# Expert products with the weights as the stationary operand, and the last two groups returned by 16-bit one-hot products

## The chip, the cores and the metric

The kernel runs on one core of a Trainium2 chip. Its time is the device time of one execution, in microseconds; the median of three runs of the kernel before is 168.27 (166.8 to 169.01). Five engines work side by side, each on its own instruction list, and wait for each other by semaphores: TensorE (PE in the rows, with PEld for its weight loads), VectorE (DVE), ScalarE (ACT), GpSimd (POOL), and SyncE (SP), which starts plain transfers. GpSimd starts the indirect ones.

## The reference

One transformer layer over 1024 tokens of width 256, in fp32: a modulated layer norm and causal attention, then a mixture of experts. The second half is what the change touches most:

```
h = layernorm(x) * (1 + cb) + sb
topk_idx, topk_w = gate(h)                 # 32 experts, 4 of them for each token
slot = position of the pair within its expert, dropped from CAP = 64 on
buf[e, slot] = h of the token              # 32 x 64 rows of 256
hh = silu(buf @ w1[e]) * (buf @ w3[e])     # w1, w3: 256 x 128 each
ob = hh @ w2[e]                            # 128 x 256
y[token] = sum over its 4 ranks of topk_w * ob[e, slot]
x = x + gb * (y + silu(h @ shared_gate) * (h @ shared_up) @ shared_down)
```

(The reference's capacity comes from 256 tokens, so 64 slots an expert; 1024 tokens make 2048 slots and many dropped pairs.)

## The kernel before, in words

Each engine's list is written out by hand; the order on an engine is the order of the code, and nothing overtakes. Attention and routing fill the first 92 us. Then the experts run in 8 groups of 4 experts, 256 slots each; a pair is two experts, so 128 slots, one per partition (PAIRS = 16).

*Before the experts.* TensorE's list begins with `fold_qk`, `mod_rows(1)`, `turn_h(0)`, `turn_h(1)`, `fold_vo`, `project_q(0)` (L1493 on). `project_q(0)` waits for ScalarE's and VectorE's copies of the turned tiles (`xn_evac`, `xn1_evac`); the latter stands on VectorE behind `moments(2, xin)`.

*Gathering.* GpSimd starts one indirect transfer for each pair (L497), which fetches 128 token rows into `slot_in`. Fourteen of them (groups 0 to 6) are started before anything else; those of group 7 follow the first two transfers that give results back.

*One group g on TensorE* (L1599 to L1674), in this order: `expert_up(g, 0)`, `turn_hid(g-1)`, `turn_slots(g+1)`, `expert_up(g, 1)`, `expert_down(g-1)`.
- `turn_slots` (L1610) transposes the 256 gathered rows; ScalarE evicts half k = 0 (L738) and VectorE half k = 1 (L1147) to `slotT`, with the modulation applied.
- `expert_up` (L1626) has the slots stationary: `slotT[:, k, 64 slots]` is the 128x64 stationary operand, and the 256 columns of w1 and w3 of one expert move. Two experts of a pair write the two halves of the partitions (`CAP * side`). A part r is 4 products and a group 8. Each fp32 product shows as two records, so a part is "x8" in a row and a group 16.
- ScalarE's `silu` (L757) waits for both parts of `expert_up(g)`, VectorE's product `expert_hid` (L1162) for that.
- `turn_hid` (L1639) transposes the result, ScalarE copies it (`hid_evac`, L745), and `expert_down` (L1648) multiplies with w2. VectorE's `expert_evac` (L1173) scales it to `ob`, and GpSimd scatters each pair to `results` in DRAM (L506).

*VectorE around group 0* runs `slot_evac(1)`, `shared_add(1)` (L1054, which waits for `shared_down(1)` on TensorE), then `expert_hid(0)`.

*The return.* Pairs 0 to 12 (BACK = 13) go by the indirect scatter; SyncE waits for all of these, loads the four rows of each token back (`yin`, eight tiles of 512 KB), and they are added: on VectorE for tiles 0, 1, 2, 3 and 6 (L1236, L1243 to L1248), on TensorE by products with the identity (L1698) for tiles 4, 5 and three ranks of 7. Pairs 13, 14 and 15 don't go through DRAM: each result is split in three 16-bit parts (ScalarE copies, VectorE subtracts), and TensorE multiplies them with one-hot maps, 3 products a tile for pair 13 (L1679) and 6 a tile for pairs 14 and 15 (L1685). The maps are made by VectorE between the groups (L1180, L1186), 24 of them. VectorE adds the sums (L1254) into `base`, and SyncE stores a tile when it is done.

## Time and profile before

| | us |
|---|---|
| median of 3 runs | 168.27 (166.8 to 169.01) |
| the profiled execution | 167.82 |
| its span, first to last instruction | 166.1 |
| TensorE busy | 144.3 (87%) |
| VectorE busy | 112.7 (68%) |
| ScalarE busy | 64.8 (39%) |
| GpSimd busy | 48.4 (29%) |
| mean granted TensorE clock | 0.965 of 2.4 GHz |

Start from the chain of work that ended last: it says which engine or wait sets each stretch. Then see in the timeline what the engines do there. TensorE's busy time tells when products are under way, not how fast; for that one takes the distance between the starts of neighbouring records. A wait whose releaser reads "remote" or "another core or an unknown queue" is one that no recorded instruction ended at that moment; the program has one core, so these are waits whose cause the profile doesn't name.

### The profile page before, as it was taken

Reading aid. Unit: us, or ns where it says so; the run is one execution under the profiler, and the core shown is the slowest. Engines: PE = TensorE matmul, PEld = TensorE weight load, DVE = VectorE, ACT = ScalarE, POOL = GpSimd, SP = SyncE. Lnnn points to the kernel's source line nnn. Section 1 sums busy time; section 2 is a strip of 40 time slices with the busy share of each in tenths; the row PEclk is TensorE's granted clock in tenths of the full one; section 3 lists DMA queues with packets and bytes.
Section 4 is the critical chain, followed back from the end, with each engine's and each line's share of the span. In section 5 each row is a group of like instructions: output and inputs, shape, how many; then the busy total and the mean of one; then the engine's idle time right before and its main releaser. Section 6 shows DMA issues by size and latency. Waiting matters only on the chain.

```text
span 166.1 us, 2755 instructions
## 1 busy us (share of the span) xinstructions
PE 144.3 (87%) x919; PEld 105.5 (64%) x919; DVE 112.7 (68%) x394; ACT 64.8 (39%) x172; POOL 48.4 (29%) x71
## 2 busy tenths in 40 slices
PE   7887999999999999999999998208994989699970
PEld 7753658676577676988887884105662655378850
DVE  2778997879977587898599240015673958376994
ACT  3343841772534467679697110002322241320000
POOL 7400006199030000030000677740373737300000
PEclk9999999999999999999999999855999999999998
DMA  4999999999999992020030244340022111169943
GB/s 123 324 363 360 419 410 377 348 348 348 349 349 348 348 353 81 4 72 0 0 111 0 54 122 112 102 111 4 0 74 74 36 43 47 51 202 377 407 157 126
DMA packets 22080, 31.28 MB, mean 188 GB/s; under 512 B 2065, under 2 KB 18231, under 8 KB 22066
## 3 DMA queue, kind: packets, MB, share of 16 engines
q1 hardware_dynamic: 20642, 27.71, 48.8%
q0 software_dynamic: 1424, 3.39, 7.4%
q8 instruction: 7, 0.11, 0.3%
q14 instruction: 7, 0.06, 0.1%
HBM read 23.65 MB, written 8.13 MB: 191 GB/s over the span
## 4 chain that ended last, share of the span: by engine, by line
PE 60%; DVE 16%; another core or an unknown queue 11%; issue 6%; DMA 3%; ACT 2%; SPq 1%; DVEq 0%
PE bank L1435 7%; PE score_pair L1292 6%; PE bank L1292 6%; PE score_pair L1487 5%; PE score_pair L1413 5%; PE score_pair L1409 5%; PE bank L1626 5%; PE bank L1487 3%; PE bank L1648 3%; DMA w_sb<-in_L_wmod_dram 3%; PE score_pair L1610 3%; PE bank L1422 2%; PE score_pair L1435 2%; PE score_pair L1639 2%
## 5 line engine op out<-in xcount | busy, mean ns | idle before, releaser
L1626 PE MATMUL bank<-w_sb,arena 128*64 128x256 f32 x128 | 18.0, 403 | 1.3 <-issue 1.3
L497 POOL DMA_INDIRECT arena<-token_rows,gather_idx x16 | 16.0, 1002 | 10.3 <-DVE gather_idx L1037 5.8
L506 POOL DMA_INDIRECT results<-arena,res_idx x11 | 11.0, 999 | 16.9 <-DVE arena L1173 14.5
L1639 PE MATMUL score_pair<-ident,h2T 128*128 128x128 f32 x16 | 3.7, 318 | 11.6 <-DVE h2T L1162 11.5
L1435 PE MATMUL bank<-arena 128*128 128x256 f32 x56 | 13.7, 381 | 0.0
L1626 PEld LDWEIGHTS bank<-w_sb,arena 128*64 128x64 f32 x128 | 8.7, 141 | 7.2 <-issue 4.7
L470 POOL TENSOR_TENSOR base<-aT,mod 128x256 f32<-128x256 f32 x8 | 5.9, 732 | 23.6 <-DVE aT L850 18.9
L1435 PEld LDWEIGHTS bank<-arena 128*128 128x128 f32 x56 | 10.2, 190 | 1.8 <-issue 0.5
L1639 PEld LDWEIGHTS score_pair<-ident,h2T 128*128 128x128 f32 x16 | 1.7, 149 | 14.9 <-DVE h2T L1162 13.8
L590 ACT ACTIVATE prob<-score_pair,nmax 128x128 f32<-128x128 f32 (+7 forms) x8 | 5.9, 742 | 11.6 <-DVE nmax L921 11.6
L1413 PE MATMUL score_pair<-arena 128*128 128x512 f32 (+3 forms) x24 | 10.1, 504 | 0.0
L1409 PE MATMUL score_pair<-arena 128*128 128x512 f32 (+3 forms) x24 | 9.8, 490 | 0.0
L1162 DVE TENSOR_TENSOR h2T<-h2T,bank 128x256 f32<-128x256 f32 x8 | 3.3, 418 | 8.5 <-ACT h2T L757 5.1
L1648 PE MATMUL bank<-w_sb,prob 128*64 128x256 f32 x64 | 8.9, 403 | 0.0
L745 ACT COPY prob<-score_pair 128x256 f32<-128x256 f32 x8 | 3.0, 372 | 15.2 <-PE score_pair L1639 14.2
L738 ACT ACTIVATE arena<-score_pair,modc 128x256 f32<-128x256 f32 x8 | 4.5, 564 | 11.1 <-PE score_pair L1610 6.3
L757 ACT ACTIVATE h2T<-bank 128x256 f32<-128x256 f32 x8 | 3.1, 384 | 14.5 <-remote 11.7
L485 POOL DMA_INDIRECT first_row<-results,first_idx x1 | 1.2, 1246 | 23.6 <-DVE rows L947 23.6
L626 ACT ACTIVATE h2T<-bank,modc 128x128 f32<-128x128 f32 x16 | 6.3, 449 | 3.9 <-PE bank L1443 3.9
L1147 DVE TENSOR_SCALAR arena<-score_pair,modc 128x256 f32<-128x256 f32 x8 | 4.3, 542 | 5.1 <-remote 4.5
L1292 PE MATMUL bank<-arena 128*128 128x256 f32 x32 | 7.5, 382 | 0.0
L920 DVE TENSOR_REDUCE bmax<-score_pair 128x1 f32<-128x128 f32 (+7 forms) x8 | 6.0, 751 | 1.9 <-PE score_pair L1413 1.9
(219 smaller groups left out, 350.4 us busy)
## 6 DMA issues: line engine op xcount, KB each, us to landing
w_sb<-in_L_ffn_w_dram SPq DMA_DIRECT2D x12, 1024.0 KB, 11.7
results<-prob SPq DMA_DIRECT2D x1, 4096.0 KB, 17.7
w_sb<-results SPq DMA_DIRECT2D x6, 512.0 KB, 7.6
token_rows<-rows SPq DMA_DIRECT2D x8, 144.0 KB
xin<-in_L_attn_x_dram SPq DMA_DIRECT2D x4, 256.0 KB, 5.9
w_sb<-in_L_wmod_dram SPq DMA_DIRECT2D x1, 1024.0 KB, 8.7
out_dram<-base SPq DMA_DIRECT2D x8, 128.0 KB, 1.8
w_sb<-in_L_attn_qkv_dram SPq DMA_DIRECT2D x1, 768.0 KB, 6.7
```

The lines of the kernel that those rows point to most:

```text
L497: nc.gpsimd.indirect_dma_start(out=slot_in[:, r, :], out_offset=None, in_=rows_d, in_offset=bass.IndirectOffsetOnAxis(ap=gather_idx[:, r:r ...
L506: nc.gpsimd.indirect_dma_start(out=results_d, out_offset=bass.IndirectOffsetOnAxis(ap=res_idx[:, r:r + 1], axis=0), in_=ob[g % 4][:, (r % ...
L626: last = a.activation(h2T[:, k, P * i:P * i + P], ring_bank(f"x{i}")[:, P * k:P * k + P], ACT.Identity, bias=modc[:, 1, k:k + 1], scale=mo ...
L920: chain(v.tensor_reduce(bmax[:, i:i + 1], score_pair[i % 2][:, 0:n], AX_X, ALU.max))
L1292: last = t.matmul(dst, lhsT, rhs, start=(n == 0), stop=(n == len(terms) - 1))
L1409: t.matmul(dst[:, 0:w], qT[:, 0, P * i:P * i + P], xnT[:, 0, 512 * b:512 * b + w], start=True, stop=False)
L1413: last = t.matmul(dst[:, 0:w], qT[:, 1, P * i:P * i + P], xnT[:, 1, 512 * b:512 * b + w], start=False, stop=True)
L1435: last = t.matmul(PV_BANK[i][:, 0:H], probT[:, i % 2, j, :], vo[:, j, :], start=(j == 0), stop=(j == i))
L1487: last = t.matmul(SH_BANK[key][:, 256 * c:256 * c + 256], w[:, k, P * ft:P * ft + P], h2T[:, k, 512 * half + 256 * c:512 * half + 256 * c ...
L1626: last = t.matmul(bank[4 + g % 2][CAP * side:CAP * side + CAP, 2 * F * r:2 * F * r + 2 * F], slotT[:, k, CAP * e:CAP * e + CAP], w13_sb[:, ...
L1639: last = t.transpose(bank[2 + g % 2][:, P * r:P * r + P], hid[:, g % 2, r, :], ident[:, :])
L1648: last = t.matmul(bank[6 + g % 2][CAP * side:CAP * side + CAP, H * r:H * r + H], hidT[:, g % 2, r, CAP * side:CAP * side + CAP], w2_sb[:, ...
```

## The change

The change has five parts.
1. `expert_up` has the weights stationary (128x128: one of w1, w3, one k, one expert), and the 64 slots of an expert move. The result is already turned (hidden unit on the partition), so `turn_hid` and `hid_evac` go, and `expert_hid` writes `hidT` directly.
2. The evictions of `slotT` are ScalarE's alone from group 2 on, two instructions a group; groups 0 and 1 are shared as before (ON_BOTH).
3. Pair 12 is returned by one-hot products too (BACK = 12): 32 maps, and 12 products a tile for pairs 12 to 15. The products are ordered by 16-bit part: first tiles 0 to 4, then tiles 5 to 7.
4. The ranks of tiles 4 to 7 are added on TensorE, 16 products with the identity, and those of tiles 0 to 3 on VectorE.
5. Ahead of the experts: half of `fold_vo` stands before `turn_h(0)`, and `xn1_evac` between the two steps of `moments(2, xin)`.

```diff
-    BACK = PAIRS - 3
+    BACK = PAIRS - 4
...
-        act_h = h2T[:, 0, 0:512].rearrange("p (b r f) -> p b r f", b=2, r=2)
-        hid = h2T[:, 0, 512:1024].rearrange("p (b r f) -> p b r f", b=2, r=2)
-        hidT = prob[:, 1, 0:512].rearrange("p (b r s) -> p b r s", b=2, r=2)
+        act_h = h2T[:, 0, 0:512].rearrange("p (b e s) -> p b e s", b=2, e=4)
+        hidT = prob[:, 1, 0:512].rearrange("p (b e s) -> p b e s", b=2, e=4)
...
-        back_first = w13_sb[:, 16].rearrange("p w k f -> p (w k f)").bitcast(BF16).rearrange("p (t q) -> p t q", t=NT)
-        first_back, last_back = ob[BACK // 2 % 4][:, H:2 * H], ob[3]
+        back_first = slot_flat[:, 0:1024].bitcast(BF16).rearrange("p (r t q) -> p r t q", r=2, t=NT)
+        first_back, last_back = ob[2], ob[3]
...
-        SUM_ORDER = [0, 1, 2, 3, 6, 4, 5, 7]
-        STORE_ORDER = [0, 1, 2, 3, 4, 6, 5, 7]
-        ON_DVE = (0, 1, 2, 3, 6)
-        SUM_BANK = [bank[b] for b in (2, 4, 3, 5, 7, 1, 6, 0)]
+        ON_DVE = (0, 1, 2, 3)
+        ON_BOTH = 2
+        MAPS = (0, 6, 13, 20, 26, 30, 32)
+        SUM_BANK = [bank[b] for b in (2, 3, 4, 5, 6, 7, 0, 1)]
...
+        up_bank = lambda g: bank[4 + g % 2][:, :].rearrange("p (e w s) -> p e w s", e=4, w=2)
...
             def slot_evac(g):
                 act.wait_ge(slotT_mm, g + 1)
-                a.activation(slotT[:, 0, 256 * g:256 * g + 256], bank[0][:, 0:256], ACT.Identity,
-                             bias=modc[:, 1, 0:1], scale=modc[:, 0, 0:1]).then_inc(slotT_act, 1)
-
-            def hid_evac(g):
-                act.wait_ge(hidT_mm, g + 1)
-                if g >= 2:
-                    act.wait_ge(down_mm, g - 1)
-                a.copy(hidT[:, g % 2], bank[2 + g % 2][:, 0:256].rearrange("p (r s) -> p r s", r=2))\
-                 .then_inc(hidT_done, 1)
+                for k in range(1 if g < ON_BOTH else KT):
+                    last = a.activation(slotT[:, k, 256 * g:256 * g + 256], bank[k][:, 0:256], ACT.Identity,
+                                        bias=modc[:, 1, k:k + 1], scale=modc[:, 0, k:k + 1])
+                last.then_inc(slotT_act, 1)
 
             slot_evac(0)
             for g in range(EGROUPS):
-                if g >= 1:
-                    hid_evac(g - 1)
                 if g + 1 < EGROUPS:
                     slot_evac(g + 1)
                 act.wait_ge(up_mm, g + 1)
                 if g >= 2:
                     act.wait_ge(hid_done, g - 1)
-                a.activation(act_h[:, g % 2], bank[4 + g % 2][:, :].rearrange("p (r w f) -> p r w f", r=2, w=2)[:, :, 0, :],
-                             ACT.Silu).then_inc(silu_done, 1)
-            act.wait_ge(ob_done, BACK + 1)
+                a.activation(act_h[:, g % 2], up_bank(g)[:, :, 0, :], ACT.Silu).then_inc(silu_done, 1)
+            act.wait_ge(ob_done, PAIRS - 2)
             a.copy(first_parts[:, 0], first_back).then_inc(first_parted, 1)
-            hid_evac(EGROUPS - 1)
+            act.wait_ge(ob_done, PAIRS)
+            a.copy(last_parts[:, 0], last_back).then_inc(last_parted, 1)
...
                     step(v.bn_stats(st[:, i, :], src[:, i, :]))
+                if between:
+                    between()
...
-            moments(2, xin)
-            xn1_evac()
+            moments(2, xin, xn1_evac)
...
-                    dve.wait_ge(hidT_mm, g - 1)
-                v.tensor_tensor(hid[:, g % 2], act_h[:, g % 2],
-                                bank[4 + g % 2][:, :].rearrange("p (r w f) -> p r w f", r=2, w=2)[:, :, 1, :],
-                                ALU.mult).then_inc(hid_done, 1)
+                    dve.wait_ge(down_mm, g - 1)
+                v.tensor_tensor(hidT[:, g % 2], act_h[:, g % 2], up_bank(g)[:, :, 1, :], ALU.mult).then_inc(hid_done, 1)
...
+            def back_maps(first, end):
+
+                for n in range(first, end):
+                    r, i = n % 2, n // 2 % NT
+                    to = back if n < 2 * NT else back_first
+                    pair = (PAIRS - 2 if n < 2 * NT else BACK) + r
+                    v.tensor_scalar(to[:, r, i, :], count_f[:, :], float(P * i), slot_token[:, pair:pair + 1],
+                                    ALU.add, ALU.is_equal).then_inc(back_done, 1)
...
             for g in range(EGROUPS - 1):
-                slot_evac(g + 1)
+                if g + 1 < ON_BOTH:
+                    slot_evac(g + 1)
                 if g == 0:
                     shared_add(1)
                 expert_hid(g)
...
                    expert_evac(g - 1)
-                if 1 <= g < 5:
-                    back_map(2 * g - 2)
-                    back_map(2 * g - 1)
-                elif g >= 5:
-                    for i in range(4 * g - 20, 4 * g - 16):
-                        back_map_first(i)
+                    back_maps(MAPS[g - 1], MAPS[g])
+            expert_hid(EGROUPS - 1)
             scores_of_slots(EGROUPS - 1)
             expert_evac(EGROUPS - 2)
-            expert_hid(EGROUPS - 1)
+            shared_add(3)
+            expert_evac(EGROUPS - 1)
             first_rest_of(1)
-            first_rest_of(2)
-            expert_evac(EGROUPS - 1)
-            shared_add(3)
             last_rest_of(1)
             shared_add(2)
+            first_rest_of(2)
             last_rest_of(2)
             dve.wait_ge(base_done, NB)
             dve.wait_ge(scale_done, 1)
...
             def add_ranks(i):

                 dve.wait_ge(y_loaded[i], 16)
+                chain(v.tensor_tensor(yin[i][:, 0:2 * H], yin[i][:, 0:2 * H], yin[i][:, 2 * H:4 * H], ALU.add))
+                chain(v.tensor_tensor(yin[i][:, 0:H], yin[i][:, 0:H], yin[i][:, H:2 * H], ALU.add))
...
+            def add_sums(i):
+
+                dve.wait_ge(sum_mm, i + 1)
...
+            for i in ON_DVE:
+                add_ranks(i)
+                add_sums(i)
+            for i in range(len(ON_DVE), NT):
+                add_sums(i)
...
             mod_rows(1)
+            fold_vo(0)
             turn_h(0)
             turn_h(1)
-            fold_vo()
+            fold_vo(1)
             project_q(0)
...
-                for k in range(KT):
-                    for side in range(2):
-                        e = 4 * g + 2 * r + side
-                        last = t.matmul(bank[4 + g % 2][CAP * side:CAP * side + CAP, 2 * F * r:2 * F * r + 2 * F],
-                                        slotT[:, k, CAP * e:CAP * e + CAP], w13_sb[:, e, :, k, :],
-                                        start=(k == 0), stop=(k == KT - 1))
+                for e in (2 * r, 2 * r + 1):
+                    for what in range(2):
+                        slots = slice(CAP * (4 * g + e), CAP * (4 * g + e) + CAP)
+                        last = product(up_bank(g)[:, e, what, :], [(w13_sb[:, 4 * g + e, what, k, :], slotT[:, k, slots])
+                                                                   for k in range(KT)])
...
-            def turn_hid(g):
+            def expert_down(g):
                 pe.wait_ge(hid_done, g + 1)
-                if g >= 2:
-                    pe.wait_ge(hidT_done, g - 1)
-                elif g == 0:
-                    pe.wait_ge(base_done, 2)
-                for r in range(2):
-                    last = t.transpose(bank[2 + g % 2][:, P * r:P * r + P], hid[:, g % 2, r, :], ident[:, :])
-                last.then_inc(hidT_mm, 1)
-
-            def expert_down(g):
-                pe.wait_ge(hidT_done, g + 1)
                 if g >= 2:
                     pe.wait_ge(ob_done, 2 * g - 2)
                 for r in range(2):
                     for side in range(2):
                         last = t.matmul(bank[6 + g % 2][CAP * side:CAP * side + CAP, H * r:H * r + H],
-                                        hidT[:, g % 2, r, CAP * side:CAP * side + CAP],
+                                        hidT[:, g % 2, 2 * r + side, :],
...
             last_g = EGROUPS - 1
-            turn_hid(last_g - 1)
             expert_up(last_g, 0)
+            expert_up(last_g, 1)
             expert_down(last_g - 1)
-            expert_up(last_g, 1)
-            shared_down(3, (0,))
-            turn_hid(last_g)
-            shared_down(3, (1,))
+            shared_down(3)
             expert_down(last_g)
             shared_down(2)
...
+            def return_first(tiles, m):
+
+                pe.wait_ge(*((first_parted, m + 1) if m < 2 else (first_rest, 2)))
+                for i in tiles:
+                    if m == 0 and i == 5:
+                        pe.wait_ge(ob_done, PAIRS)
+                    if m == 0 and i == 6:
+                        pe.wait_ge(base_done, NB)
+                    for r in range(2):
+                        t.matmul(SUM_BANK[i][:, 0:H], back_first[:, r, i, :], first_parts[:, m, H * r:H * r + H],
+                                 start=(m == 0 and r == 0), stop=False)
+
+            def return_last(tiles, m):
+
+                pe.wait_ge(*((last_parted, m + 1) if m < 2 else (last_rest, 2)))
+                for i in tiles:
+                    for r in range(2):
+                        done = m == 2 and r == 1 and i in ON_DVE
                         last = t.matmul(SUM_BANK[i][:, 0:H], back[:, r, i, :], last_parts[:, m, H * r:H * r + H],
+                                        start=False, stop=done)
+                    if done:
+                        last.then_inc(sum_mm, 1)
+
...
-            for i in (0, 1, 3, 2, 6):
-                return_first(i)
-            for i in (0, 1, 2, 3, 6, 4):
-                return_last(i)
-            for i in (5, 7):
-                return_first(i)
-                return_last(i)
-            add_ranks(4)
-            add_ranks(5)
-            add_ranks(7, 1)
+            pe.wait_ge(back_done, 4 * NT)
+            pe.wait_ge(base_done, 2)
+            early, late = range(5), range(5, NT)
+            return_first(early, 0)
+            return_last(early, 0)
+            return_first(early, 1)
+            return_last(early, 1)
+            return_first(early, 2)
+            return_last(early, 2)
+            for m in range(3):
+                return_first(late, m)
+                return_last(late, m)
+            for i in range(len(ON_DVE), NT):
+                add_ranks(i)
```

TensorE's list in one group of the loop (g = 5; w_sb holds the experts' weights, arena `slotT` and the gathered rows, prob `hidT`). Before:

```order
L1626 MATMUL bank<-w_sb,arena 64x256 [waits hid_done,slotT_dve,slotT_act]
L1626 MATMUL bank<-w_sb,arena 64x256 x3
L1639 MATMUL score_pair<-ident,h2T 128x128 [waits hidT_done,hid_done]
L1639 MATMUL score_pair<-ident,h2T 128x128
L1610 MATMUL score_pair<-ident,arena 128x128 [waits slotT_dve,slotT_act,gathered6]
L1610 MATMUL score_pair<-ident,arena 128x128 x3
L1626 MATMUL bank<-w_sb,arena 64x256 x4
L1648 MATMUL bank<-w_sb,prob 64x256 [waits ob_done,hidT_done]
L1648 MATMUL bank<-w_sb,prob 64x256 x3
```

The same group in the changed kernel (L1246 is the helper `product`, which `expert_up` calls now; L1565 is `turn_slots`, L1592 `expert_down`):

```order
L1246 MATMUL bank<-arena,w_sb 128x64 [waits hid_done,slotT_dve,slotT_act]
L1246 MATMUL bank<-arena,w_sb 128x64 x7
L1565 MATMUL score_pair<-ident,arena 128x128 [waits slotT_dve,slotT_act,gathered6]
L1565 MATMUL score_pair<-ident,arena 128x128 x3
L1246 MATMUL bank<-arena,w_sb 128x64 x8
L1592 MATMUL bank<-w_sb,prob 64x256 [waits ob_done,hid_done]
L1592 MATMUL bank<-w_sb,prob 64x256 x3
```

Eight products of 256 moving columns became sixteen of 64, and the two transposes, with the wait for `hid_done` that stood in the middle of the group, are gone; that wait is now ahead of `expert_down`, the last piece.

The end of TensorE's list, from the last `shared_down` on, before (L1679 pair 13, L1685 pairs 14 and 15, L1698 the identity products; without waits):

```order
L1292 MATMUL score_pair<-shd_sb,aT 128x256 x4
L1679 MATMUL score_pair<-xin,w_sb 128x256 x3
L1679 MATMUL bank<-xin,w_sb 128x256 x6
...
L1685 MATMUL bank<-h2T,xin 128x256 x18
L1679 MATMUL score_pair<-xin,w_sb 128x256 x3
L1685 MATMUL score_pair<-h2T,xin 128x256 x6
L1679 MATMUL score_pair<-xin,w_sb 128x256 x3
L1685 MATMUL score_pair<-h2T,xin 128x256 x6
L1698 MATMUL bank<-w_sb,ident 128x256 x4
L1698 MATMUL score_pair<-w_sb,ident 128x256 x7
```

And in the changed kernel, its last ten rows (L1624 is pairs 12 and 13, L1633 pairs 14 and 15, L1646 the identity):

```order
L1624 MATMUL bank<-xin,arena 128x256 x2
L1624 MATMUL score_pair<-xin,arena 128x256 x4
L1633 MATMUL bank<-h2T,xin 128x256 x2
L1633 MATMUL score_pair<-h2T,xin 128x256 x4
L1624 MATMUL bank<-xin,arena 128x256 x2
L1624 MATMUL score_pair<-xin,arena 128x256 x4
L1633 MATMUL bank<-h2T,xin 128x256 x2
L1633 MATMUL score_pair<-h2T,xin 128x256 x4
L1646 MATMUL bank<-w_sb,ident 128x256 x8
L1646 MATMUL score_pair<-w_sb,ident 128x256 x8
```

The identity products grew from 11 to 16, and the one-hot ones from 72 to 96.

## Rows read from the trace of the kernel before

**Rows 1.** Busy time, clock, transfers of three stretches: first stall, groups, return.

```profile
core 0: us, PE busy (x) PEld busy (x) DVE busy (x) ACT busy (x) POOL busy (x), PEclk, DMA share, GB/s
97.75:112.54 14.79, 6.29 (x41) 3.74 (x40) 2.76 (x6) 1.51 (x3) 9.60 (x10) 0.81 0.43 110
112.54:146.43 33.89, 29.50 (x217) 18.04 (x217) 20.78 (x73) 9.64 (x23) 15.01 (x15) 0.93 0.13 41
146.43:163.85 17.42, 14.56 (x103) 12.44 (x102) 15.46 (x31) 1.24 (x2) 0.00 (x0) 1.00 0.79 285
```

**Rows 2.** Chain that ended last, expert stretch: start us, us, what.

```profile
99.09 4.46 another core or an unknown queue
...
104.12 7.32 another core or an unknown queue
...
118.66 0.44 PE score_pair L1610 x4
...
120.11 0.86 PE bank L1648 x8
120.98 0.86 PE bank L1626 x8
...
123.21 3.96 issue
...
133.12 1.46 another core or an unknown queue
...
138.84 4.36 another core or an unknown queue
...
146.43 1.92 PE score_pair L1292 x8
```

**Rows 3.** Timeline of the first stall: start us, us, engine line op [idle before <-releaser].

```profile
100.84 1.08 PE L1626 MATMUL bank<-w_sb,arena 128*64 128x256 f32 x8
...
101.85 1.13 PE L1292 MATMUL score_pair<-shd_sb,aT 128*128 128x256 f32 x4
...
107.88 0.38 ACT L757 ACTIVATE h2T<-bank 128x256 f32<-128x256 f32 x1 [3.74 <-remote]
...
111.47 0.69 DVE L1054 TENSOR_TENSOR base<-score_pair,base 128x512 f32<-128x512 f32 x1 [7.35 <-remote]
112.07 0.41 DVE L1162 TENSOR_TENSOR h2T<-h2T,bank 128x256 f32<-128x256 f32 x1
```

**Rows 4.** Timeline of a later stall, around group 3.

```profile
122.58 1.08 PE L1626 MATMUL bank<-w_sb,arena 128*64 128x256 f32 x8
...
126.75 0.38 ACT L757 ACTIVATE h2T<-bank 128x256 f32<-128x256 f32 x1 [3.02 <-remote]
```

**Rows 5.** Waits: engine line waited for: us in total, times, longest us.

```profile
ACT h2T L757 <- remote: 11.7, 4, 4.0
...
ACT h2T L757 <- PE bank L1626: 2.7, 4, 1.4
```

**Rows 6.** The chain, fp32 products with 32 columns and with one column moving.

```profile
28.39 1.77 PE score_pair L1292 x16
...
53.46 1.26 PE bank L1292 x12
```

**Rows 7.** The page, part 5: ScalarE's eviction of `slotT`.

```profile
L738 ACT ACTIVATE arena<-score_pair,modc 128x256 f32<-128x256 f32 x8 | 4.5, 564 | 11.1 <-PE score_pair L1610 6.3
```

**Rows 8.** The chain: fp32 products of 256 columns, and 16-bit ones.

```profile
96.18 1.74 PE bank L1292 x8
...
151.00 0.67 PE bank L1685 x6
```

**Rows 9.** Timeline: SyncE's first load of `results`.

```profile
145.05 0.32 SPq L419 DMA_DIRECT2D w_sb<-results  x1
```

**Rows 10.** Timeline: `turn_h(0)`, just ahead of `fold_vo`.

```profile
16.36 0.66 PE L1363 MATMUL bank<-ident,rows 128*128 128x128 f32 x4 [1.15 <-ACT rows L567]
```

**Rows 11.** The chain: `fold_vo`.

```profile
17.62 1.73 PE bank L1292 x8
```

More of the change, by code:

```diff
@@ L218, in adaln_attention_moe @@
         y_loaded = [sem(f"y_loaded{i}") for i in range(NT)]
-        y_rest_loaded = {i: sem(f"y_rest_loaded{i}") for i in (0, NT - 1)}
+        y_rest_loaded = sem("y_rest_loaded")
         y_last_loaded = sem("y_last_loaded")
@@ L419, in _ @@
                     sp.dma_start(yin[i][:, 0:2 * H], results_rows[:, i, 0:2 * H]).then_inc(y_loaded[i], 16)
-                    end = 4 * H if i == 0 else 3 * H
-                    sp.dma_start(yin[i][:, 2 * H:end], results_rows[:, i, 2 * H:end]).then_inc(y_rest_loaded[i], 16)
+                    sp.dma_start(yin[i][:, 2 * H:3 * H], results_rows[:, i, 2 * H:3 * H]).then_inc(y_rest_loaded, 16)
             sp.dma_start(yin[NT - 1][:, 3 * H:], results_rows[:, NT - 1, 3 * H:]).then_inc(y_last_loaded, 16)
-            for n, i in enumerate(STORE_ORDER):
-                store(sp, n, i)
+            for i in range(NT):
+                store(sp, i)
             sp.wait_ge(out_stored, 16 * NT)
@@ L792, in _, with moments @@
             v.tensor_copy(silu_c[:, :, :], cc[:, 1, :].unsqueeze(2).to_broadcast([P, KT, P])).then_inc(silu_c_done, 1)
-            def moments(n, src):
+            def moments(n, src, between=None):
                 which, first, count = RSQRT[n]
@@ L1251, in add_sums @@
-            def add_sums(i):
-                dve.wait_ge(sum_mm, SUM_ORDER.index(i) + 1)
-                last = v.scalar_tensor_tensor(out=base[:, i, :], in0=SUM_BANK[i][:, 0:H], scalar=scale2[:, i:i + 1],
-                                              in1=base[:, i, :], op0=ALU.mult, op1=ALU.add)
-                if i in ON_DVE:
-                    chain(last)
-                else:
-                    last.then_inc(final_done, 1)
-            add_sums(0)
-            add_sums(1)
-            add_rank(0, 0)
@@ L1328, in fold_qk, with fold_vo @@
                 last.then_inc(wqk_mm, 1)
-            def fold_vo():
-                pe.wait_ge(ring_drained, ring["wT2"] + 1)
-                pe.wait_ge(wo_loaded, 16)
-                for k in range(KT):
-                    last = product(bank[6][:, H * k:H * k + H], [(wT[:, 2, j, k, :], wo_sb[:, j, :])
-                                                                 for j in range(KT)])
-                last.then_inc(wvo_mm, 1)
+            def fold_vo(k):
+                if k == 0:
+                    pe.wait_ge(ring_drained, ring["wT2"] + 1)
+                    pe.wait_ge(wo_loaded, 16)
+                last = product(bank[6][:, H * k:H * k + H], [(wT[:, 2, j, k, :], wo_sb[:, j, :]) for j in range(KT)])
+                if k == KT - 1:
+                    last.then_inc(wvo_mm, 1)
             def turn_gate():
@@ L1603, in turn_slots @@
                     pe.wait_ge(slotT_act, g)
-                    pe.wait_ge(slotT_dve, g)
+                    pe.wait_ge(slotT_dve, min(g, ON_BOTH))
                 else:
@@ L1656, in _ @@
                 expert_up(g, 0)
-                if g >= 1:
-                    turn_hid(g - 1)
                 turn_slots(g + 1)
```

75 lines of the change are left out of this document (11 added, 64 removed).

## The prediction, made before the changed kernel ran

> **What bounds the kernel now.** The page gives TensorE the largest busy share of all engines, which doesn't say what sets the time, so I read it stretch by stretch. I cut the part that the change touches in three [rows 1]: a first stall (97.75 to 112.54), the other expert groups (112.54 to 146.43, which is the end of the last `expert_down`; call it T), and the return (146.43 to 163.85, VectorE's last addition). In the first, TensorE is busy for 6.3 of 14.8 us; in the second for 29.5 of 33.9.
>
> The chain of waits shows what fills the rest [rows 2]. Between TensorE's steps stand pieces that no recorded instruction explains: 4.46 and 7.32 us in the first stretch, 3.96, 1.46 and 4.36 (9.8 together) in the second. The timeline shows what they are [rows 3]. TensorE's part `expert_up(0, 1)` begins at 100.84 and is over at 101.92, but ScalarE, which waits only for it, starts at 107.88. `shared_down` is over at 102.98, and VectorE, which waits for that, starts at 111.47; only then comes `expert_hid(0)` at 112.07, on which TensorE's `turn_hid(0)` depends. Later the same: over at 123.66, answered at 126.75 [rows 4]. I call these late answers. Not every one is late: of the eight waits for `silu`, four were released by TensorE's product and four by something unnamed [rows 5]. Once an answer arrives, work runs on densely. So the expert stretch is set by TensorE's own 24.1 us of work (33.9 - 9.8) and by late answers that its order doesn't cover. GpSimd's indirect transfers are under way in these stretches (9.6 and 15.0 us of issuing, [rows 1]), and in the last, which has none, TensorE and VectorE run almost without a gap, clock at 1.00.
>
> **The expert products.** Before, a part is 8 records of 256 columns, two halves of the array at once, in 0.86 us [rows 2], so 1.72 a group. After, a group is 16 products, so 32 records, each with a new 128x128 fp32 weight and 64 columns to move. No row has 64 columns. The nearest: 12 records with 32 columns took 1.26 us, 0.105 each; 16 records with one column took 1.77 us, 0.111 each [rows 6]. One column costs no less than 32, so it is the weight that sets the pace, and 64 columns (a quarter of the 0.217 that a full-array record of 256 takes, 1.74 / 8 [rows 8], so 0.054) fit beneath it. I take 0.11: 3.5 us a group, 1.8 more than before. Bounds: 0.105 if all is hidden, 0.165 if weight and columns add up. On this the Trainium skill speaks against the change ("TensorE: Matmul & The Clock Gate", Part 3, what overlaps and what doesn't): a weight load overlaps a running matmul only where it goes to another row group, and here all use all rows. By that rule the sum would be 0.165 a record, 5.3 us a group. The rows with one and with 32 columns speak for overlap; it stays a rival.
>
> **What goes.** The two transposes, ScalarE's copy, and the place where they stood. Before, from the end of `expert_up(g, 1)` to `turn_hid(g)` TensorE had `expert_down` (0.86) and a part (0.86) to do, 1.7 us, of which `silu` and `expert_hid` take 0.38 + 0.41 and their starts 0.1: some 0.8 us of cover for a late answer. After, between the same part and `expert_down(g)` stand 0.86 + 1.75 + 0.44 + 1.75 = 4.8 us, so 3.9 of cover. The late answers of [rows 4] (3.1 us) and the last two pieces of [rows 2] fit in that. The last group has `expert_down(6)` and `shared_down(3)` in between, 2.6 us, cover 1.7. The evictions of `slotT` have 0.56 us twice on ScalarE [rows 7] where they had one beside VectorE's; TensorE has 1.75 + 0.86 = 2.6 us to do meanwhile, so 1.4 of cover. VectorE loses six evictions and gains eight maps; between groups it is less than two thirds busy [rows 1], and TensorE now takes longer, so that is hidden.
>
> **T.** The order ahead of `expert_hid(0)` on VectorE is as before, so I leave it at 112.07: the first stall stays, and in it TensorE can now do groups 0 and 1's `expert_up` and `turn_slots(2)` whole. What it still has from 112.54: six groups of `expert_up`, 21.0; eight `expert_down` at 0.86 [rows 2], 6.9; five `turn_slots` at 0.44 [rows 2], 2.2; `shared_down(3)`, 1.7. Together 31.8. The clock: 0.93 in this stretch, so 0.07 x 33.9 = 2.4 us are lost, which I keep. Late answers that outlast the cover: 0.7, of a possible 0 to 3. That is 34.9 against 33.9: T moves by **+1.0**.
>
> **The return.** Before, T to the end takes 17.4, with VectorE busy for 15.5 [rows 1]: it is the bound. After, VectorE has about 28 instructions there instead of 31, at 0.50 each 14 us. But TensorE has, from T: `shared_down(2)` 1.9 [rows 2]; 96 one-hot products instead of 72, at 0.67 / 6 = 0.112 [rows 8], 10.7; 16 identity products, so 32 records at 0.217 [rows 8], 6.9. Then one addition of 0.5. That is 20.0, so TensorE is the bound and the return takes **+2.6**. Its waits for parts of the results are covered: VectorE finishes them some 4.5 us after T (four subtractions or additions of 0.69 and two evictions), and TensorE needs the last at T + 7. The loads of `results` start at 145.05 [rows 9], after the scatter of pair 12, which goes now; they cannot start later against T than before, and tile 4 is wanted at T + 12.6. So I cost the dropped scatter at nothing: the identity products hide it, and it would be worth at most the 1 to 2 us by which loads come earlier if the loads were the bound.
>
> **Ahead of attention.** Half of `fold_vo` (1.73 / 2 = 0.87, [rows 11]) moves into a gap of 1.15 us [rows 10]. VectorE's later steps slip by about as much as the eviction that now goes first. Between 0 and 0.87 I take half: **-0.4**.
>
> **The sum:** +1.0 + 2.6 - 0.4 = +3.2 us on the profiled 167.82, so **171.0**. The median shown is 168.27, 0.45 above the profiled execution; against it this is +1.6%. A measurement of this kernel can tell about 2% from no change, so 164.9 to 171.6 counts as the same. With the bounds of the terms this case spans 169 to 173; chance 0.48, some three fifths of it below 171.6.
>
> **Rivals.**
> - *The answers come on time* (0.25). For it: before the first product with a 64-column stationary operand, answers came on time under the same transfers, and those products give up half of their share. Against it: nothing in the rows ties lateness to that form. Then TensorE works through: `shared_down` over at 102.98 + 1.8 for two longer groups = 104.8; then 7 x 3.5 + 6 x 0.44 + 8 x 0.86 + 1.7 = 35.7, T = 140.5, 5.9 earlier. Total 167.82 - 5.9 + 2.6 - 0.4 = **164.1**, faster.
> - *The answers come late in part* (0.12), the first stall being shorter by half: about **167.5**.
> - *The new evictions uncover* (0.12): late answers to `turn_slots` as long as the 3.1 us of [rows 4] outlast the cover of 1.4 by 1.7. Three such give 5.1: **175 to 176**. It decides from a lateness of 1.4 us on.
> - *Weight and columns add up* (0.03): 0.054 x 32 = 1.7 a group, six groups, 10.4 more: **181**.
>
> **Chances and range.** Faster: the first rival's cases below 164.9 and a few of the second, 0.25. Same: 0.4, from the forecast's lower part and the second rival. Slower: 0.35. The range of 163 to 174 takes in the first rival, the second and the forecast; the rest of the last two is left out.
>
> **What would show it.** Records of `expert_up` 0.11 apart; no wait of TensorE inside groups 2 to 6; `expert_hid(0)` again near 112; T near 147.5; in the return VectorE waiting for TensorE before its last four additions, and SyncE's loads landing before TensorE wants them. I would be wrong if T comes near 140 (the late answers went with the form of the products), or if the one-hot products wait for their parts.

## The result: 203.1 us, 22% slower, and the profile after

The changed kernel takes 203.12 us (median of 10 runs, 202.3 to 204.66) against 167.26 (165.05 to 170.4) for the kernel before. The ratio is 1.223, 95% interval 1.217 to 1.229. (Some executions of a kernel are a few per cent slower at a lower clock; each ratio here and below compares the fast executions of both kernels alone, so it isn't the quotient of the medians.) Forecast were 171.0 and a range of 163 to 174. The profiled execution took 204.23, its span is 202.5.

The page first: busy time, and the row of the granted clock (span in 40 slices).

```profile
PE 192.0 (95%) x1065; PEld 155.0 (77%) x1065; DVE 109.5 (54%) x391; ACT 65.4 (32%) x170; POOL 47.5 (23%) x70
...
PEclk9999999999999999999995555555555555589999
...
L1246 PE MATMUL bank<-arena,w_sb 128*128 128x64 f32 x256 | 54.1, 402 | 3.7 <-issue 3.7
```

TensorE is busy 95% of the span and waits for almost nothing. Yet for 14 slices of 5.06 us, 71 us, its clock reads 5 tenths: the lower of its two levels, 1.2 GHz.

The same three stretches as in [rows 1] (columns as there):

```profile
97.75:113.94 16.19, 12.26 (x75) 10.92 (x74) 2.70 (x6) 1.75 (x4) 10.00 (x10) 0.79 0.40 102
113.94:180.50 66.56, 66.56 (x300) 56.40 (x299) 19.38 (x75) 9.19 (x20) 14.09 (x14) 0.51 0.18 63
180.50:200.34 19.84, 19.32 (x137) 16.77 (x136) 13.78 (x27) 1.83 (x3) 0.00 (x0) 1.00 0.31 111
```

Nearly all of the loss stands in the middle one: 66.56 us where there were 33.89, so 32.7 of the 36.4 us by which the span grew. TensorE is busy in every microsecond of it, at a mean clock of 0.51. The chain that ended last shows it at the size of a group (start us, us, what):

```profile
99.78 1.97 PE bank L1246 x16
...
102.20 1.73 PE bank L1246 x16
...
104.85 3.68 issue
108.53 3.65 PE bank L1246 x16
...
113.66 3.31 PE bank L1246 x16
116.97 1.91 PE bank L1592 x8
118.87 3.61 PE bank L1246 x16
122.48 0.85 PE score_pair L1565 x4
...
176.16 3.33 PE score_pair L1246 x8
179.49 1.01 PE bank L1592 x8
180.50 1.92 PE score_pair L1246 x8
```

The pause at 104.85 is put down to "issue", but what TensorE needs next is the evicted `slotT` of group 1. Its transposes are over at 102.20 by the record, and ScalarE starts their eviction (L735) only at 107.84: a late answer of the kind that the prediction describes, and TensorE resumes 0.13 us after that eviction. Sixteen records of `expert_up` take 1.73 to 1.97 us ahead of the pause, and 3.31 to 3.65 behind it; `expert_down` (L1592) takes 1.91 instead of 1.01, `turn_slots` (L1565) 0.85 instead of 0.44. The clock by the microsecond shows when (TensorE alone: busy time, records, clock, transfers):

```profile
106.00:107.00 1.00, 0.00 (x0) 1.00 0.53 148
107.00:108.00 1.00, 0.00 (x0) 0.65 0.27 69
108.00:109.00 1.00, 0.47 (x3) 0.50 0.65 138
...
117.00:118.00 1.00, 1.00 (x6) 0.50 0.00 0
...
178.00:179.00 1.00, 1.00 (x4) 0.52 1.04 426
179.00:180.00 1.00, 1.00 (x9) 1.00 1.01 414
```

It falls in the pause, as it does in the kernel before:

```profile
106.00:107.00 1.00, 0.00 (x0) 0.90 0.19 60
...
116.00:117.00 1.00, 1.00 (x6) 0.50 0.00 0
117.00:118.00 1.00, 1.00 (x12) 0.98 0.00 0
```

There it falls in the microsecond after 106 and is back at 117, 4.5 us after TensorE has resumed at 112.5. After the change it comes back only at 179. What runs just then is `shared_down(3)` behind `expert_down(6)`, from 174.26 on: 256 columns a record, for longer than in any group before it.

### The profile page after: what moved, and what is told of

Its sections match the earlier page's. It is cut to its first block, busy times and chain, and to the rows that moved or that the text cites. A ratio compares the mean times of both kernels' runs of the same rounds, so it can differ in the third digit from the quotient of the medians.

```text
span 202.5 us, 3023 instructions
## 1 busy us (share of the span) xinstructions
PE 192.0 (95%) x1065; PEld 155.0 (77%) x1065; DVE 109.5 (54%) x391; ACT 65.4 (32%) x170; POOL 47.5 (23%) x70
## 4 chain that ended last, share of the span: by engine, by line
PE 84%; DVE 6%; issue 4%; DMA 3%; ACT 1%; SPq 1%; DVEq 0%
PE bank L1246 30%; PE score_pair L1246 7%; PE bank L1592 7%; PE bank L1389 5%; PE score_pair L1441 4%; PE score_pair L1367 4%; PE score_pair L1363 4%; PE score_pair L1565 3%; DMA w_sb<-in_L_wmod_dram 3%; PE bank L1441 3%; PE bank L1376 2%; PE score_pair L1646 2%; PE bank L1646 2%; PE score_pair L1389 2%; PE bank L1624 1%
## 5 line engine op out<-in xcount | busy, mean ns | idle before, releaser
L1246 PEld LDWEIGHTS bank<-arena,w_sb 128*128 128x128 f32 x256 | 52.8, 314 | 9.0 <-issue 9.0
L1246 PE MATMUL bank<-arena,w_sb 128*128 128x64 f32 x256 | 54.1, 402 | 3.7 <-issue 3.7
L1150 DVE TENSOR_TENSOR prob<-h2T,bank 128x256 f32<-128x256 f32 x8 | 3.4, 420 | 38.4 <-ACT h2T L746 38.4
L735 ACT ACTIVATE arena<-score_pair,modc 128x256 f32<-128x256 f32 x14 | 7.3, 561 | 43.7 <-PE score_pair L1565 35.4
L1592 PE MATMUL bank<-w_sb,prob 128*64 128x256 f32 x64 | 14.9, 616 | 0.0
L1592 PEld LDWEIGHTS bank<-w_sb,prob 128*64 128x64 f32 x64 | 5.9, 208 | 3.9 <-issue 3.0
L1565 PE MATMUL score_pair<-ident,arena 128*128 128x128 f32 x32 | 7.9, 387 | 0.2 <-issue 0.2
L1159 DVE SCALAR_TENSOR_TENSOR arena<-bank,slot_score,mod 128x256 f32<-128x256 f32 x12 | 5.2, 479 | 4.9 <-PE bank L1592 4.9
L1246 PE MATMUL score_pair<-arena,w_sb 128*128 128x512 f32 x16 | 7.3, 597 | 0.3 <-issue 0.3
L1246 PE MATMUL bank<-arena 128*128 128x256 f32 x32 | 7.5, 382 | 0.0
L1246 PE MATMUL score_pair<-shd_sb,aT 128*128 128x256 f32 x24 | 7.5, 460 | 0.0
L1259 PE MATMUL score_pair<-ones_bf 128*128 128x128 bf16 x72 | 6.0, 266 | 1.1 <-POOL ones_bf L426 1.1
```

The lines of the kernel that those rows point to most:

```text
L735: last = a.activation(slotT[:, k, 256 * g:256 * g + 256], bank[k][:, 0:256], ACT.Identity, bias=modc[:, 1, k:k + 1], scale=modc[:, 0, k:k ...
L1246: last = t.matmul(dst, lhsT, rhs, start=(n == 0), stop=(n == len(terms) - 1))
L1565: last = t.transpose(bank[k][:, P * r:P * r + P], slot_in[:, 2 * g + r, P * k:P * k + P], ident[:, :])
L1592: last = t.matmul(bank[6 + g % 2][CAP * side:CAP * side + CAP, H * r:H * r + H], hidT[:, g % 2, 2 * r + side, :], w2_sb[:, 4 * g + 2 * r + ...
```

## The experiments

**Theory A**: the clock falls in the pause, and groups whose expert products move 64 columns don't bring it back. **Theory B**: something else of the change holds the clock down or slows TensorE (the number of weight loads, the return, the evictions), or the pause is the cause by itself. Later came **C** (other work of this stretch keeps the clock down) and **D** (64 columns lose a clock won back). The kernel before, run beside each of the three batches, had medians of 167.8, 167.34 and 166.5.

### 1. Each slot moved twice

```diff
-  last = product(up_bank(g)[:, e, what, :], [(w13_sb[...], slotT[:, k, slots]) ...])
+  times = 1 if (e, what) == (3, 1) else 2
+  at = CAP * (2 * e + what)
+  last = product(bank[4 + g % 2][:, at:at + CAP * times],
+                 [(w13_sb[...], slotT[:, k, slots].unsqueeze(1).to_broadcast([P, times, CAP])) ...])
```

The spare 64 columns fall on a place that the next product overwrites.

> The changed kernel, but each expert product moves the 64 slots of its expert twice (128 columns; the second 64 results are overwritten by the next product). Same number of products and weight loads, same waits. In the changed kernel the granted clock fell at 107.3 us, in a pause of 3.7 us, and stayed at half for 71.7 us although TensorE never stopped; the kernel before has the same kind of pause and got full clock back 4.5 us after it. Theory A (the form of the products holds the clock down: the array moves columns only for half of each weight load, so it looks half idle): with 128 columns the array moves all the time, the clock comes back within some 10 us of the pause, records stay 0.11 apart at full clock, last expert_down near 150, total 170 to 175. Rival B (what holds the clock down is the dense stream of fp32 weight loads, or the clock stays down for another reason once it fell): the clock stays at half, total 200 to 210.

Measured: **175.32 us** (175.14 to 176.01), ratio 1.069 (1.052 to 1.087). The kernel does more work, with the same weights in the same order, and is 28 us faster. Its chain:

```profile
112.82 2.95 PE bank L1246 x16
...
133.39 1.98 PE bank L1246 x16
135.37 0.44 PE score_pair L1565 x4
135.81 1.73 PE bank L1246 x16
137.54 1.01 PE bank L1596 x8
138.56 1.98 PE bank L1246 x16
```

The granted clock falls in the microsecond after 108, when TensorE has just resumed (107.43), and is full again from 116 on. A group then takes 138.56 - 133.39 = 5.17 us, against 9.67 after the change. It also shows what sets the length of a record: 16 of them with 128 columns still take 1.73 to 1.98 us. So the columns are hidden beneath the weight, and B falls for the weight loads, of which there are as many here.

### 2. Twice in groups 0 to 3 alone

```diff
+  times = 1 if (e, what) == (3, 1) or g >= 4 else 2
```

> As moves_twice, but only groups 0 to 3 move their slots twice (128 columns); groups 4 to 7 move 64 columns as in the changed kernel. In moves_twice the clock was back at full 7 us after it fell, before group 2 was over, so groups 4 to 7 begin at full clock, with no pause ahead of them. Theory A, strong form (products of 64 columns under full-size weights lose the clock by themselves): it falls again during groups 4 to 7, the distance of their records goes from 0.11 to 0.22, last expert_down 8 to 14 us later than in moves_twice, total 183 to 190. Theory A, weak form (they only fail to win it back): it stays up, total 174 to 177 as in moves_twice.

Measured: **175.13 us** (174.47 to 175.8, 2 runs), ratio 1.061 (1.040 to 1.082). The clock falls in the microsecond after 109 (TensorE had resumed at 108.44), is back at 116 and stays through groups 4 to 7 and their 64 columns. The first and the last of these groups in the chain:

```profile
134.17 1.93 PE bank L1246 x16
...
144.41 3.71 PE bank L1246 x32
```

The weaker form of A holds: products of 64 columns keep a clock that they find.

### 3. Twice in groups 1 and 2 alone

```diff
+  times = 2 if g in (1, 2) and (e, what) != (3, 1) else 1
```

> The kernel after, with the products of expert groups 1 and 2 alone moving each slot twice (128 columns); groups 0 and 3 to 7 move 64. Theory A (only the climb back from half clock needs the columns): full clock again by about 118 and kept, T near 152, total 174 to 178, as with all groups moved twice. Rival D (64 columns lose the clock again): half clock from group 3 or 4 on, total 190 to 203. If the clock returns later than the end of group 2 it does not return at all: 203 to 206.

Measured: **173.84 us** (173.42 to 175.56), ratio 1.062 (1.048 to 1.076), T at 150.47. The clock of its first microseconds behind the pause, columns as above:

```profile
107.00:108.00 1.00, 0.00 (x0) 0.50 0.53 129
108.00:109.00 1.00, 0.96 (x4) 0.50 0.56 138
...
112.00:113.00 1.00, 1.00 (x6) 0.50 0.00 0
113.00:114.00 1.00, 1.00 (x8) 0.74 0.00 0
114.00:115.00 1.00, 1.00 (x12) 1.00 0.00 0
```

TensorE is busy as after the change (0.96 to 1.00 here, 0.78 to 1.00 there from 109 on), under transfers of about the same size; what differs is how many columns the products of group 1 move. The clock is back within that group and stays to the end, five groups of 64 columns included, though TensorE waits once for 0.56 us among them (126.84). D falls.

### 4. Other products in the middle

20 bf16 products of 512 columns, read by nobody, behind `expert_up(2, 1)` and `expert_down(1)`; all expert products move 64.

```diff
+  if g == 2:
+      for _ in range(20):
+          t.matmul(bank[3][:, :], ones_bf[:, :], ones_bf[:, :].unsqueeze(1).to_broadcast([P, 4, P]), ...)
```

> The kernel after, with 20 more bf16 products of 512 columns on TensorE behind expert_up(2, 1) and expert_down(1); nothing else is changed, and nothing reads them. All expert products still move 64 columns. Theory A (products of 64 columns don't win a full clock back once it has fallen, but keep one that they find): half clock from about 107 to the extra products, full clock within them or soon after, and it stays full through groups 3 to 7: x16 rows of 1.73 to 1.98 there, T near 165, total 179 to 189. Rival C (what keeps the clock down is something else in this stretch, such as the transfers or the load of all products together): the extra products change nothing for the groups behind them, x16 rows of 3.3 to 3.6 stay, total 203 + 4 to 9 = 207 to 212. Rival D (the clock comes back in the extra products, but 64 columns lose it again): total 195 to 208.

Measured: **185.32 us** (184.55 to 185.76), ratio 1.129 (1.117 to 1.141). The chain:

```profile
118.77 3.61 PE bank L1246 x16
...
123.23 3.31 PE bank L1246 x16
126.54 1.91 PE bank L1592 x8
128.44 5.41 PE score_pair L1609 x20
133.85 1.73 PE bank L1246 x16
...
154.13 3.72 PE bank L1246 x32
```

Half clock up to the extra products, back within them (0.79 in the microsecond after 130, then 1.00), and kept through five groups. The extra products take 5.4 us, and the kernel still ends 17.8 us earlier than without them. That needs no change of the expert products, so nothing in their results or order holds the clock down. C falls.

### 5. Part 1 undone

Slots stationary, the transposes and ScalarE's copy back; evictions, head and return of the changed kernel.

```diff
-  last = product(up_bank(g)[:, e, what, :], [(w13_sb[...], slotT[:, k, slots]) ...])
+  last = t.matmul(bank[4 + g % 2][CAP * side:CAP * side + CAP, 2 * F * r:2 * F * r + 2 * F],
+                  slotT[:, k, CAP * e:CAP * e + CAP], w13_sb[:, e, :, k, :], ...)
...
+  turn_hid(g - 1)   # and hid_evac on ScalarE, as before
```

> The changed kernel with its first part undone: slots stationary, 256 columns moving, turn_hid and ScalarE's copy back in their old places; the slot evictions on ScalarE, pair 12 by one-hot products, the order of the return and the head stay as changed. Theory A: the clock comes back as in the kernel before, last expert_down at 146 to 149, return 20.0 after it instead of 17.4, total 168 to 172, so at least 30 of the 36 us lie in the first part. Rival: the other parts have a share of their own beyond 3 us, total 174 or more.

Measured: **169.64 us** (167.06 to 172.54). By the medians, which come from two batches, 203.12 - 169.64 = 33.5 of the 35.9 us lie in part 1. T is at 144.48 and the return takes 19.8.

### 6. The pause filled

16 products like those of experiment 4 right behind `shared_down(1)`, where the pause begins.

```diff
   shared_down(1, (1,))
+  for _ in range(16):
+      t.matmul(bank[3][:, :], ones_bf[:, :], ones_bf[:, :].unsqueeze(1).to_broadcast([P, 4, P]), ...)
```

> The changed kernel with 16 idle products (16-bit, 512 columns each, into a bank that nobody reads, 0.22 us each, 3.5 us in all) behind the first shared_down of group 0, where TensorE waited from 104.8 to 108.5. Theory A: the pause was only the occasion. Without it the clock still falls while the 64-column products run, perhaps later, and doesn't come back before the return: total 190 to 203. Rival C (only the pause pulled it down, and these products hold a clock that is up): no fall, last expert_down near 147 to 150, total 168 to 173.

Measured: **206.54 us** (205.88 to 208.45), ratio 1.257 (1.236 to 1.277). The clock did what theory A said, but the total is above both forecasts, and the run doesn't test what it was made for, since the pause was not filled. The chain has group 1's transposes here:

```profile
102.36 0.44 PE score_pair L1565 x4
```

And the timeline (start us, us, engine, line, what, count, idle before):

```profile
105.30 2.11 PE L1608 MATMUL score_pair<-ones_bf 128*128 128x512 bf16 x9
107.59 0.60 PE L1608 MATMUL score_pair<-ones_bf 128*128 128x512 bf16 x2 [0.19 <-issue]
108.33 0.56 ACT L735 ACTIVATE arena<-score_pair,modc 128x256 f32<-128x256 f32 x1 [8.22 <-remote]
...
109.77 0.38 PE L1608 MATMUL score_pair<-ones_bf 128*128 128x512 bf16 x1 [1.05 <-issue]
111.17 0.38 PE L1608 MATMUL score_pair<-ones_bf 128*128 128x512 bf16 x1 [1.02 <-issue]
```

Products that wait for no one start 0.7 or 1.4 us apart from 107.6 on, where nine before them took 2.11 us together. TensorE itself crawls here. But ScalarE's late start isn't explained by that: the transposes that it waits for are over at 102.80 by the record, and sixteen records of `expert_up`, four of `shared_down` and eleven of the extra products follow them before ScalarE starts at 108.33. Either TensorE's signal arrives late or its recorded times are too early; no run tells which. The clock read 1.00 to 111, fell in the microsecond after, and stayed at half to the end of the groups like the changed kernel's. So it fell here without a pause like that of 3.68 us, the longest idle piece ahead of it being 1.05 us, and again 64 columns didn't bring it back. Whether the changed kernel would keep a full clock if it never fell is still not tested on its own; experiments 2 to 4 show it from the moment at which the clock is back.

### 7. Late answers: fewer transfers at a time, a later start, a later reader

The prediction's first stall came as foretold; what makes it was open. Three kernels built on the one *before*.

Gathers started 3 groups ahead instead of 6:

```diff
-  AHEAD = 6
+  AHEAD = 3
```

> The kernel before with GpSimd running 3 groups ahead instead of 6: only 6 indirect gathers before the first scatter waits for its result, the rest between the scatters. Nothing else moves. Theory L (late answers to TensorE come from many indirect transfers at the same time as a dense stream of TensorE records): in the first stall the answers that were 5.9 and 8.4 us late come less than 2 us late, expert_hid(0) runs at 104 to 106 instead of 112; later ones may be late, total 160 to 168. Rival (lateness has another cause): expert_hid(0) again near 112 and total 166 to 170.

Measured: **166.85 us** (166.51 to 168.8), ratio 1.020 (0.996 to 1.044). The chain:

```profile
100.27 4.60 another core or an unknown queue
...
108.95 0.42 DVE h2T L1162
...
115.09 2.84 DMA arena<-token_rows,gather_idx
```

The second late answer is gone, the first (4.60) is not. `expert_hid(0)` is 3.1 us earlier than in the kernel before, not the 6 to 8 that were expected of theory L, and the gain is handed back at 115.09, where TensorE now waits for a gather (and at 127.43, 3.20).

TensorE's expert work started only when seven groups are gathered:

```diff
-  pe.wait_ge(gathered[g], 32)
+  pe.wait_ge(gathered[6 if g == 0 else g], 32)
```

> The kernel before, but TensorE waits with the first turn_slots until the gathers of groups 0 to 6 have all landed (at 112 us) instead of that of group 0. Theory L (late answers need indirect transfers under way): groups 0 to 4 have no late answer, and since the first stall ended at 112 anyway, the end moves by no more than the 5 us of work that TensorE had done in it, minus what later late answers give back: total 166 to 173. Rival (the late answers belong to TensorE's dense stream alone): answers are as late as before after 112, expert_hid(0) comes near 120, total 175 or more.

Measured: **172.5 us** (172.12 to 172.88, 2 runs), ratio 1.045 (1.026 to 1.064). The timeline, with no gather under way:

```profile
119.06 0.38 ACT L757 ACTIVATE h2T<-bank 128x256 f32<-128x256 f32 x1 [0.46 <-PE bank L1626]
...
120.11 0.69 DVE L1054 TENSOR_TENSOR base<-score_pair,base 128x512 f32<-128x512 f32 x1 [1.53 <-PE score_pair L1292]
```

The two answers for which ScalarE and VectorE stood idle for 3.74 and 7.35 us in [rows 3] come at once, and so do all others to about 128. Then the last gathers and the scatters run, and one of 1.7 us is late again (132.66).

`turn_hid` one part later and `expert_down` a group later, so more cover without the change:

```diff
-  if g >= 1:
-      turn_hid(g - 1)
...
+      turn_hid(g - 1)
...
+  if g >= 2:
+      expert_down(g - 2)
```

> The kernel before with turn_hid one place later in a group (behind expert_up(g, 1)) and expert_down one group later, and ScalarE's and VectorE's steps moved with them; all instructions are the same. Between the end of expert_up and the turn_hid that waits for its answer TensorE now has 3.2 us of work instead of 1.7, so 2.3 us of cover instead of 0.8. In the first stall turn_slots(2) and expert_up(1, 1), 1.3 us, are done before TensorE waits. If the cover is what counts: 3 to 5 us less, total 162 to 165. Rival (a late TensorE is late with everything, so cover gives nothing): within 1 us of the kernel before.

Measured: **167.8 us** (166.97 to 170.58, 6 runs), ratio 1.017 (1.005 to 1.029); T at 146.09. Cover gains nothing that can be measured, as its rival said. Why is not shown.

### 8. The harmless parts alone

The head and the evictions on ScalarE, on the kernel before.

```diff
+  fold_vo(0)
   turn_h(0)
   turn_h(1)
-  fold_vo()
+  fold_vo(1)
...
+  for k in range(1 if g < ON_BOTH else KT):
+      last = a.activation(slotT[:, k, 256 * g:256 * g + 256], bank[k][:, 0:256], ACT.Identity, ...)
```

> The kernel before with two parts of the change alone: fold_vo split around turn_h with the scale-and-shift evictions of attention's input between the moments, and the evictions of slotT from group 2 on all on ScalarE. Expert products, transposes, the four transfers and the return are those of before. With the expert part so reduced, the last expert_down came at 144.48 in the kernel with slots stationary, against 146.43 before; with the return of before (17.4) that would end at about 162 against 163.85, a ratio of 0.985 to 0.995. Rival: the 1.95 us there are scatter of the stalls, and it is the same within 1%.

Measured: **166.3 us** (164.75 to 167.7, 6 runs) against 166.5, ratio 1.013 (1.004 to 1.023), T at 146.30. The hoped-for gain isn't there. That fits the rival, by which the earlier T of experiment 5 is scatter of the stalls. None of these kernels beats the one before.

## Why the prediction was wrong, step by step

- **The step that failed is the clock**: "0.93 in this stretch, so 0.07 x 33.9 = 2.4 us are lost, which I keep". It was taken over from groups whose products move 256 columns and put on groups that move 64. I looked at how many columns fit beneath a weight, and not at whether the new form would bring the clock back after a pause that I had myself left in place. By the same formula (1 - 0.51) x 67 = 32.8 us are lost in place of 2.4. Experiments 1 to 4 show this cause: each brings the clock back, three by wider expert products and one by other products, and takes back 17.8 to 29.3 us of the 36. The Trainium skill ("TensorE: Matmul & The Clock Gate", What's actually happening) says that how busy TensorE has lately been sets its clock, and that instructions are not counted. If TensorE's busy rows stood for that, the clock should have come back as in the kernel before; it did not in 70 us of products with gaps of 0.22 us at most. The measurement decides: a busy row of 1.00 doesn't tell that the clock will rise.
- **Records 0.11 apart**: right at full clock, 1.73 / 16 = 0.108 and 1.97 / 16 = 0.123, and right on overlap. The Trainium skill's rule that a weight load overlaps only where it goes to another row group ("TensorE: Matmul & The Clock Gate", What overlaps and what doesn't) doesn't hold here: 64 and 128 columns take nearly the same time (1.93 and 1.98 us for the first 16 records of a group, 1.73 for the others with either). At half clock they are 0.207 to 0.228 apart.
- **TensorE's own work**: at full clock a group is 1.93 + 1.73 for `expert_up` (experiment 3), 0.44, and 1.01 for `expert_down`, so six groups of `expert_up` come to 22.0, eight `expert_down` to 8.1, turns 2.2, `shared_down(3)` 1.9: 34.2, not 31.8. The 3.5 a group and the 0.86 of an `expert_down` were each short by about 0.15; an `expert_down` took 0.86 behind the old `expert_up`, and takes 1.01 behind products with a weight over the whole array. A second slip: I let TensorE do group 1's `expert_up` whole in the first stall, but it did only half; `expert_up(1, 1)`, 1.7 us at full clock, starts at 113.66. So 35.9 us of work were left.
- **T**: 180.50, not 147.5. From the parts: start of the rest 113.66 instead of 112.54 (+1.1); work 35.9 instead of 31.8 (+4.1); clock, what the 66.84 us from 113.66 to T exceed 35.9 by, 30.9 instead of 2.4 (+28.5); late answers 0 instead of 0.7. Sum +33.0, as measured. (The 30.9 are less than the 32.8 of the formula because at half clock a record takes somewhat less than twice its time: 3.61 us for 16, against 1.93.)
- **`expert_hid(0)` near 112**: right, at 113.53. The first stall is there again. The timeline:

```profile
107.84 0.56 ACT L735 ACTIVATE arena<-score_pair,modc 128x256 f32<-128x256 f32 x1 [8.34 <-remote]
...
112.92 0.69 DVE L1043 TENSOR_TENSOR base<-score_pair,base 128x512 f32<-128x512 f32 x1 [4.54 <-remote]
113.53 0.41 DVE L1150 TENSOR_TENSOR prob<-h2T,bank 128x256 f32<-128x256 f32 x1
```

  VectorE's L1043 (`shared_add`) waits for products that end at 104.85 by the record, and it starts at 112.92. Only products over the whole array stand before it, so lateness isn't tied to the form with a 64-column stationary operand; the rival *answers on time* falls.
- **No waits in groups 2 to 6**: right. VectorE and ScalarE wait for TensorE there, never the reverse, but at half clock that is easily so. At full clock one wait appears: 1.07 us in experiment 1 (127.12), 1.04 in experiment 2 (127.97) and 0.56 in experiment 3 (126.84), none in experiment 4.
- **The return 20.0, TensorE the bound**: right, 19.84 from T to the end. The one-hot products take 10.5 us (182.43 to 192.91; forecast 10.7), the identity products 3.46 + 3.47 = 6.9 (6.9). VectorE waits 1.02, 1.24 and 1.25 us for TensorE before its last three additions, not four. SyncE issues the loads between 171.8 and 176.7; nothing waits for them. The return takes 2.4 us more than in the kernel before, and this is part of what experiments 1 to 3 still lose against it.
- **Ahead of attention -0.4**: 0.37 gained in its own stretch: the inputs come 0.88 later than in the profile before, and `project_q(0)` starts only 0.51 later. Nothing of it can be seen in the total (experiment 8).
- **New evictions uncover, weight and columns add up**: neither happened.
- With the clock restored (experiment 3, 173.84) the kernel lands 2.8 above the forecast and inside the range. Even so it is 6% slower than the kernel before (ratio 1.062), and no form of the change that was tried pays. Of the other terms only the work was off by much (4.1 us); what was missing was a rival in which the clock does not come back. Its price could have been worked out: 31.8 us of work take 63.6 at half clock, 29.4 more than with 2.4 lost, so 200. The list had nothing above 181.

That the forecast of 171.0 lies near experiments 1 to 3 is no success of the prediction: they measure another kernel.

## What to carry to other kernels

A mean granted clock is a result, not a property of a stretch: where an edit changes the form of the products that follow a pause, ask what brings the clock back behind it, and give "it stays at half" a chance and a price. If TensorE reads busy for 95% of the span and the kernel is slower, look at the row of the granted clock before anything else. Where small moving operands follow a pause, some wide products right behind it can be cheaper than none: here 128 columns instead of 64 in two groups turned 203 us into 174, and cost next to nothing themselves (1.98 us for 16 records instead of 1.93).

## What the runs showed of the hardware

- With fp32 products of a 128x128 weight and 64 columns, TensorE ran at 1.2 GHz from 109 to 179 without a pause of more than 0.22 us. With 128 columns and the same weights it was back at 2.4 GHz before group 1 had ended; with bf16 products of 512 columns, within 5.4 us. Found at full clock, groups with the same 64-column products kept it for 14 us in experiment 2 (134.17 to 148.13), 25 in experiment 3 (121.21 to 146.51) and 24 in experiment 4 (133.85 to 157.85). That is shown; which property of the products decides is not, since 128 columns differ from 64 both in columns and in the share of time in which columns move. No run separates the two.
- The fall doesn't need one long pause. It came within a pause of 3.68 us in the changed kernel, about a microsecond after TensorE had resumed in experiments 1 and 2, and in experiment 6 among products with idle pieces of at most 1.05 us between them.
- While gathers are under way TensorE's instructions can start 0.7 us or a multiple of it apart, even where they wait for nothing (experiment 6). In the same stretches ScalarE and VectorE start up to 8.5 us after what they wait for is over by TensorE's record; whether the two have one cause is not shown. With no gather under way neither happens (the second kernel of experiment 7, to about 128). Loading of the program doesn't explain it: in the first stall of the kernel before, the queues that load instructions move no packet between 98 and 112.5, where its late answers lie. Why gathers do this stays open: no run changed the transfers' form with their number kept.
